# Key scalars moved from GpSimd to VectorE, gates made one item ahead, and a prefix item's first chunk without its key-state product

## What was changed

The sums of squares are scaled as they are taken (a quarter for keys, 128 for queries). VectorE adds the epsilon, takes the reciprocal and multiplies it in one operation with two rows of a table (minus an eighth of one plus the tanh, and its product with the remaining decay, made once at the start). GpSimd keeps one power for the root of the norm. The masked gates of the next item are made on GpSimd between its gate step 1 and the key norm. For the first chunk of a prefix item, whose state is zero, the key-state product and the right side are left out; the inverse multiplies the values, and the state is set rather than updated.

```diff
-            def key_scalars(s):
...
-                pool.tensor_tensor(rk, ss[:, NC:2 * NC], minus_half[:, 0:NC], ALU.pow).then_inc(S["scal_k"], 1)
...
+            def key_norms(s):
+
+                pool.tensor_tensor(sca[s.r][:, NK:NK + NC], ss[:, NC:2 * NC], plus_half[:, :], ALU.pow
+                                   )._wait_ge(S["ssk_eps"], s.n + 1).then_inc(S["nk_ready"], 1)
...
             def slot(a, s, v, d, c, o):
...
                 if full(c):
                     step(c, 0)
                     gates(c, 1)
-                if a is not None:
-                    masked_g(a)
                 if s is not None:
                     start_solver(s)
...
                 if full(c):
                     step(c, 1)
-                if a is not None:
-                    key_scalars(a)
+                if a is not None and a.n + 1 < ITEMS:
+                    masked_g(Item(a.n + 1))
+                if a is not None:
+                    key_norms(a)
                 if full(c):
                     step(c, 2)
...
+            def key_scalars(s):
+
+                cs = slice(s.half * NC, (s.half + 1) * NC)
+                need(dve, S["nk_ready"], s.n)
+                dve.tensor_scalar(ss[:, NC:2 * NC], sums[:, NC:2 * NC], EPS_NORM, None, ALU.add
+                                  )._wait_ge(S["ssk_ready"], s.n * NC + NC).then_inc(S["ssk_eps"], 1)
+                dve.reciprocal(rk2[:, :], ss[:, NC:2 * NC])._wait_ge(S["ssk_eps"], s.n + 1).then_inc(S["rk2_ready"], 1)
+                dve.tensor_tensor(sca[s.r][:, NAA:NAA + 4 * NC].rearrange("p (w h c) -> p w h c", w=2, h=2),
+                                  rk2[:, :].unsqueeze(1).unsqueeze(1).to_broadcast([P, 2, 2, NC]),
+                                  table[:, BETA:EXP_REST + 1:EXP_REST - BETA, cs, 2 * s.k:2 * s.k + 2].rearrange("p w c h -> p w h c"),
+                                  ALU.mult)._wait_ge(S["rk2_ready"], s.n + 1).then_inc(S["sc_ready"], 1)
...
             def right_side(c, j, h):
 
+                if not c.carried(j):
+                    return
...
             def state(c, j):
 
+                if not c.carried(j):
+
+                    dve.wait_ge(S["su_done"], c.n * NC + j + 1)
+                    dve.tensor_scalar(states[:, c.k, :], X[:, 0:2 * P], -1.0, None, ALU.mult).then_inc(S["s_upd"], 2)
+                    return
...
                 if d is not None:
                     right_side(d, 1, 0)
                     right_side(d, 1, 1)
+                if a is not None:
+                    key_scalars(a)
                 if s is not None:
                     solve(s, 13, 14)
...
             def states_in(c, j):
...
+                if not c.carried(j):
+                    need(pe, S["s_upd"], n * NU)
+                    return
                 ks = mm(X[:, 0:2 * P], kt[c.r][:, cs], states[:, c.k, :], start=True, stop=True)
...
```

More of the change, by code:

```diff
@@ L54 @@
 BETA, G_, EXP_G, EXP_REST, EXP_ALL = range(5)
-RQ, NK, NAA, EGQ, NAR = 0, NC, 2 * NC, 4 * NC, 6 * NC
+RQ, NK, EGQ, NAA, NAR = 0, NC, 2 * NC, 4 * NC, 6 * NC
 RING = 4
@@ L60, with carried_steps @@
 WC = KD * 2 * P + 2 * D
+def carried_steps(items):
+    return NC * items - (items - items // HALVES)
 class Item(NamedTuple):
@@ L112, in before, with carried, carried_step @@
         return of_prefix * (self.n - self.f) + of_full * self.f
+    def carried(self, j):
+        return self.full or j > 0
+    def carried_step(self, j):
+        return carried_steps(self.n) + j + (1 if self.full else 0)
     def part(self, i):
@@ L144, in adaln_block @@
         second_half = sb("second_half", [P, 1])
-        minus_half = sb("minus_half", [P, 8])
+        minus_half = sb("minus_half", [P, NC])
+        plus_half = sb("plus_half", [P, NC])
         prefix_flag = sb("prefix_flag", [P, 1])
@@ L196, in adaln_block @@
         sums = sb("sums", [P, 2 * NC])
-        rs = sb("rs", [P, 2 * NC])
-        rk2 = sb("rk2", [P, 3 * NC])
+        rk2 = sb("rk2", [P, NC])
         solve_tmp = sb("solve_tmp", [NU * NSB, SB * SB // 4 + SB])
@@ L255, in adaln_block @@
         th_ready silu_done kk_done kq_done kkm_ready kqm_ready qt_done ssq_ready ssk_ready
-        scal_k scal_q sc_ready scq_ready kt_done ktok_ready v_tr vs_ready lt_ready pt_ready
+        ssk_eps ssq_eps rk2_ready nk_ready rq_ready sc_ready scq_ready kt_done ktok_ready v_tr vs_ready lt_ready pt_ready
         lb_out lb_in tb_init solve_step tb_out t16_in
@@ L383, in _ @@
             setup(pool.memset(minus_half[:, :], -0.5))
+            setup(pool.memset(plus_half[:, :], 0.5))
             setup(pool.memset(ident[:, :], 0.0))
@@ L398, in _ @@
                 setup(pool.memset(m[:, :, :], 0.0))
-            setup(pool.memset(t64, 0.0))
-            setup(pool.memset(states[:, :, :], 0.0), True)
+            setup(pool.memset(t64, 0.0), True)
             assert issued[0] == POOL_SETUP
@@ L412, in _ @@
             pool.wait_ge(S["thb_ready"], 1)
-            pool.tensor_scalar(table[:, BETA, :, :], th_b[:, :, :], 0.5, 0.5, ALU.mult, ALU.add).then_inc(S["beta_ready"], 1)
+            pool.tensor_scalar(table[:, BETA, :, :], th_b[:, :, :], -0.125, -0.125, ALU.mult, ALU.add).then_inc(S["beta_ready"], 1)
             pool.wait_ge(S["beta_ready"], 1)
+            pool.wait_ge(S["exp_ready"], 2)
+            pool.tensor_tensor(table[:, EXP_REST, :, :], table[:, EXP_REST, :, :], table[:, BETA, :, :], ALU.mult
+                               ).then_inc(S["beta_ready"], 1)
             pool.wait_ge(S["g_ready"], 1)
-            pool.wait_ge(S["exp_ready"], 2)
             pool.wait_ge(S["in_small"], 16 * 5)
@@ L430, in masked_g @@
                 need(pool, S["ht_psum"], 2 * KD)
-                need(pool, S["d_done"], a.n * 2)
                 for h in range(2):
+                    need(pool, S["d_done"], (a.n - 1) * 2 + h + 1)
                     for c in range(NC):
@@ new lines, in key_norms, with query_scalars @@
+            def key_norms(s):
+                pool.tensor_tensor(sca[s.r][:, NK:NK + NC], ss[:, NC:2 * NC], plus_half[:, :], ALU.pow
+                                   )._wait_ge(S["ssk_eps"], s.n + 1).then_inc(S["nk_ready"], 1)
+            def query_scalars(s):
+                rq = sca[s.r][:, RQ:RQ + NC]
+                need(pool, S["o_ready"], (s.f - 1) * NC)
+                pool.wait_ge(S["ssq_ready"], s.f * NC + NC)
+                pool.tensor_scalar(ss[:, 0:NC], sums[:, 0:NC], 1.0, 4 * P * EPS_NORM, ALU.mult, ALU.add).then_inc(S["ssq_eps"], 1)
+                pool.wait_ge(S["ssq_eps"], s.f + 1)
+                pool.tensor_tensor(rq, ss[:, 0:NC], minus_half[:, :], ALU.pow).then_inc(S["rq_ready"], 1)
+                pool.wait_ge(S["rq_ready"], s.f + 1)
@@ L465, in key_scalars @@
                 cs = slice(s.half * NC, (s.half + 1) * NC)
                 for h in range(2):
[L467 to L489, removed]
+                    pool.tensor_tensor(sca[s.r][:, EGQ + h * NC:EGQ + (h + 1) * NC], rq,
@@ L554, in slot @@
                     gates(d, 0)
+            masked_g(Item(0))
             slots(slot)
@@ L628, in k_rows @@
                                )._wait_ge(S["kt_done"], n + 1).then_inc(S["ktok_ready"], 1)
-                need(act, S["scal_k"], n * 8)
+                need(act, S["ssk_eps"], n)
                 act.wait_ge(S["ktok_ready"], n + 1)
@@ L632, in k_rows @@
                     act.activation(squares[:, :, :], ktok[s.r][:, c, :].rearrange("p (a b) -> p a b", a=NC), ACT.Square,
-                                   accum_out=sums[:, NC + c:NC + c + 1]).then_inc(S["ssk_ready"], 1)
+                                   scale=0.5, accum_out=sums[:, NC + c:NC + c + 1]).then_inc(S["ssk_ready"], 1)
                     act.wait_ge(S["ssk_ready"], n * NC + c + 1)
@@ L643, in q_sums @@
                 act.wait_ge(S["qt_done"], s.f + 1)
-                need(act, S["scal_q"], s.f * 3)
+                need(act, S["ssq_eps"], s.f)
                 for c in range(NC):
                     act.activation(squares[:, :, :], PB[0][:, c * P:(c + 1) * P].rearrange("p (a b) -> p a b", a=NC), ACT.Square,
-                                   accum_out=sums[:, c:c + 1]).then_inc(S["ssq_ready"], 1)
+                                   scale=float(P) ** 0.5, accum_out=sums[:, c:c + 1]).then_inc(S["ssq_ready"], 1)
                     act.wait_ge(S["ssq_ready"], s.f * NC + c + 1)
@@ L652, in v_rows @@
                 n, r = s.n, s.r
-                need(act, S["r_ready"], (n - 3) * NU)
-                act.wait_ge(S["sc_ready"], n * 2 + 2)
+                need(act, S["r_ready"], 2 * carried_steps(n - 3))
+                act.wait_ge(S["nk_ready"], n + 1)
                 for c in range(NC):
@@ L710, in new_values @@
                 n = c.n
-                act.wait_ge(S["scal_k"], n * 8 + 8)
+                act.wait_ge(S["sc_ready"], n + 1)
                 need(act, S["su_done"], n * NC + j)
@@ L895, in _ @@
             dve.wait_ge(S["exp_ready"], 2)
+            dve.wait_ge(S["beta_ready"], 2)
```

(21 more changed lines are left out.)

## What the kernel has to compute

```python
def _l2norm(x, eps=EPS):                       # EPS = 1e-06
    return x * jax.lax.rsqrt(jnp.sum(x * x, axis=-1, keepdims=True) + eps)
...
q = _l2norm(q) * (1.0 / Dk ** 0.5)
k = _l2norm(k)
...
def step(state, inp):
    q_t, k_t, v_t, g_t, b_t = inp
    state = state * jnp.exp(g_t)[..., None, None]
    kv_pred = jnp.einsum('bhk,bhkv->bhv', k_t, state)
    delta = b_t[..., None] * (v_t - kv_pred)
    state = state + jnp.einsum('bhk,bhv->bhkv', k_t, delta)
    out_t = jnp.einsum('bhk,bhkv->bhv', q_t, state)
    return (state, out_t)
state0 = jnp.zeros((B, H, Dk, Dv), dtype=jnp.float32)
```

## Where the time went without the edit

| | |
|---|---|
| time before | 1186.54 us, median of 3 (1183.2 to 1186.65) |
| the profiled execution's own time, and its span | 1184.73 us, 1183.2 us |
| busy, share of the span | PE 88%, DVE 72%, ACT 67%, POOL 48% |
| one pair of items in the steady state, 582.06 to 644.92 us | 62.86 us: PE busy 58.43, DVE 52.05, ACT 48.29, POOL 35.43 |
| masked gates (L434, POOL) | 256 of 681 ns, 169.4 us |
| key-state products (L1398, PE) | 256 of 414 ns (two a chunk), 85.0 us |
| power of the key scalars (L456, POOL) | 1.02 to 1.04 us each |
| chain that ended last | PE 51%, POOL 21%, ACT 9%, issue 8%, DVE 7% |

### One profiled run, no edit

The page is one execution under the profiler, slowest core; times in us unless marked ns, Lnnn a source line. Parts: engine busy times, 40 slices in busy tenths (PEclk is TensorE's granted clock), DMA queues, the critical chain, the costliest instruction groups (busy, mean ns, idle before and its releaser), DMA issues.

```text
span 1183.2 us, 34649 instructions; the slowest of 8 cores (1170.8 to 1183.2 us)
## 1 busy us (share of the span) xinstructions
PE 1043.9 (88%) x11438; PEld 729.8 (62%) x11438; DVE 857.5 (72%) x2559; ACT 793.8 (67%) x2297; POOL 567.7 (48%) x1129
## 2 busy tenths in 40 slices
PE   5566999999999999999999999999999999888587
PEld 4333666666666666666666666666666666666335
DVE  3476878887888888887878787888788888642232
ACT  1454777787877787878777787878787878444210
POOL 3243336456464646564746464646546464422200
PEclk9777999999999999999999999999999999787779
DMA  4012121212112121211111212121211211130000
GB/s 137 1 28 51 33 52 31 47 33 50 35 33 50 34 50 34 49 33 37 26 48 34 50 34 50 31 51 30 50 34 33 51 34 33 16 128 24 1 1 18
DMA packets 144832, 47.19 MB, mean 40 GB/s; under 512 B 137328, under 2 KB 137584, under 8 KB 144272
## 3 DMA queue, kind: packets, MB, share of 16 engines
q1 hardware_dynamic: 144512, 44.46, 16.4%
q10 hardware_dynamic: 144, 0.52, 0.1%
HBM read 38.01 MB, written 6.95 MB: 38 GB/s over the span
## 4 chain that ended last, share of the span: by engine, by line
PE 51%; POOL 21%; ACT 9%; issue 8%; DVE 7%; DMA 2%; POOLq 1%; ACTq 0%; DVEq 0%; SPq 0%
PE pb L1241 12%; POOL gm L434 5%; PE pb L1249 5%; ACT squares L632 4%; PE x_ L1410 3%; PE j_ L1387 3%; POOL gt L515 3%; PE v_ L1307 3%; PE x_ L1422 3%; POOL rs L456 3%; PE x_ L1398 3%; PE pb L1270 2%; DVE lt L941 2%; PE y L1322 2%; PE q_ L1404 2%
## 5 line engine op out<-in xcount | busy, mean ns | idle before, releaser
L907 DVE SCALAR_TENSOR_TENSOR cv_th<-raw,conv_par,cv_th 128x512 f32<-128x512 f32 x336 | 255.7, 762 | 29.8 <-ACT cv_th L609 16.9
L1241 PE MATMUL pb<-ht,wa 128*128 128x512 f32 (+1 forms) x512 | 228.6, 571 | 6.2 <-ACT vs L656 6.2
L434 POOL TENSOR_SCALAR gm<-mask_incl,table 128x128 f32<-128x128 f32 x256 | 169.4, 681 | 0.0
L1241 PEld LDWEIGHTS pb<-ht,wa 128*128 128x128 f32 x512 | 91.0, 198 | 72.3 <-issue 70.0
L1012 DVE SCALAR_TENSOR_TENSOR states<-states,table,x_ 128x128 f32<-128x128 f32 x256 | 76.5, 338 | 80.4 <-PE x_ L1422 80.0
L968 DVE TENSOR_TENSOR solve_tmp<-blocks,tinv 64x15 f32<-64x15 f32 (+7 forms) x480 | 99.7, 208 | 25.0 <-POOL tinv L495 16.4
L608 ACT ACTIVATE raw<-pb 128x512 f32<-128x512 f32 x112 | 66.6, 595 | 72.5 <-PE pb L1241 71.8
L1003 DVE SCALAR_TENSOR_TENSOR rn<-x_,table,vs 128x128 f32<-128x128 f32 x256 | 79.7, 342 | 46.1 <-PE x_ L1398 46.0
L715 ACT ACTIVATE us_end<-x_,sca 128x128 f32<-128x128 f32 x256 | 80.0, 364 | 40.3 <-PE x_ L1410 38.8
L1422 PE MATMUL x_<-us_end,ktok 128*128 128x256 f32 x256 | 88.0, 426 | 20.4 <-ACT us L721 19.6
L515 POOL TENSOR_TENSOR gt<-ob,sg 128x256 f32<-128x256 f32 x64 | 63.1, 986 | 88.6 <-PE v_ L1317 86.6
(11 more groups left out here) (187 smaller groups left out, 2293.8 us busy)
## 6 DMA issues: line engine op xcount, KB each, us to landing
wa<-w_qkv SPq DMA_DIRECT2D x32, 512.0 KB, 4.2
wc<-w_c SPq DMA_DIRECT2D x16, 512.0 KB, 3.7
l_scratch<-lt SPq DMA_DIRECT2D x128, 32.0 KB, 1.6
t16t<-t_scratch SPq DMA_DIRECT2D x32, 128.0 KB, 2.4
blocks<-l_scratch SPq DMA_DIRECT2D x64, 32.0 KB, 2.1
t_scratch<-tinv SPq DMA_DIRECT2D x64, 32.0 KB, 1.9
cv_th<-w_gu SPq DMA_DIRECT2D x1, 2048.0 KB, 11.0
pt<-x SPq DMA_DIRECT2D x3, 512.0 KB, 12.0
```

Of the source, the lines that this page charges most:

```text
L434: pool.tensor_scalar(gm[:, unit(h, c), :], mask_incl[:, :], scalar_of(a, G_, c, h), 1.0, ALU.mult, ALU.mult).then_inc(S["gm_ready"], 1)
L907: dve.scalar_tensor_tensor(out=cv[:, i, :], in0=raw[:, i, TAIL - j:TAIL - j + TOK], scalar=conv_par[:, a.k, i, j:j + 1], in1=cv[:, i, :], ...
L1241: last = mm(PB[i % 2][:, 0:tokens.stop - tokens.start], wa[a.p][:, k, i * P:(i + 1) * P], ht[a.half][:, k, tokens], start=(k == 0), stop=( ...
```

## Forecast, written ahead of the run

TensorE's work and its 4.4 us of waits were taken to set a pair's 62.86 us. 1.1 + 0.2 - 0.2 = 1.1 us a pair, 16 pairs, 17 us, gave 1170 us, range 1158 to 1182 us.

## On the chip

Run time went down by 3.2%.

The kernel after takes 1147.87 us (median of 4; 1145.36 to 1149.26) against 1186.26 us: a ratio of 0.9679, 95% interval 0.9654 to 0.9705. In some executions cores of one die showed a lower granted clock (0.81 in place of 0.96 in one) and took longer; the ratios in this document, and the two times of the kernel with longer gates, leave these slow executions out.

What follows compares the result with a forecast made beforehand.

Steps and rivals of the forecast that it cites:

- The waits behind the prefix items' scalars: Slot with a prefix item in front: TensorE's waits of 0.82 and 0.26 us should go, 1.1 us a pair.
- The other slot: Full item's slot: GpSimd's gates and power, 6.7 us against 6.5, make the next output step 0.2 to 0.3 us later.
- The early gates: Masked gates made a slot earlier on GpSimd: TensorE's 0.19 us wait for them should go.
- The left-out product: Prefix item's first-chunk key-state product: frees about 0.43 us of TensorE, lost where TensorE waits for the later output step.
- The way to the other side: GpSimd's gates ahead of the power run later than counted: 1.5 us a pair delay, about 1193 us; slower, chance 0.09.

## Review

### Why the prediction was right in its direction and half short in its size

The main cause: the key scalars' ten small operations on GpSimd stood in a chain that set the pace of every pair of items, and moving them to VectorE broke it. With everything changed but the scalars left on GpSimd the kernel took 1182.4 us, no faster than before (ratio 1.0004). With the scalars moved alone it took 1152.67 us (0.974), and with the scalars moved and the product left out, but the gates in their old place, 1146.95 us (0.9697), as fast as the whole change at 1147.87 us (0.9679).

- **The waits behind the prefix items' scalars (counted 1.1 us a pair, 17 us in all): right in kind, somewhat high.** In the kernel after TensorE's waits for the state and for the output at this place are gone, 0.82 and 0.26 us in the pair that was read. With the full items' scalars put back on GpSimd, so that only the prefix items' are on VectorE, the kernel took 1174.45 us, 1.0% or 12 us below the kernel before, and that includes the left-out product. The pair that was read was one of the longer ones: pairs came at 62.05 and at some 62.9 us, and in one of the shorter TensorE waited at this place only 0.29 us for the output and not at all for the state.

- **The other slot gains nothing, since gates and power in front of the output step take 6.7 us in place of 6.5: this step failed.** It held two errors, and together they hid a gain of 24 us.

  The first is a size. The gates' 5.66 us were taken along to a new place, and there they took 3.70 us, so that the output step came after 4.7 us and not after 6.7. With 2.2 us of idle operations added behind the gates the kernel took 1168 to 1170 us: with gates of the length that was counted, the time would have come out close to the forecast.

  The second is what the slot was worth. The prediction took the 0.19 us that TensorE waited for the gates as all that GpSimd's lateness cost there. With the scalars alone moved to VectorE, TensorE's program is the one of the kernel before, and the two can be laid side by side, from the first value transposes of the full item to the first product with the gates of the next item. Before (it ends with the product at 650.69 us that waits 0.19 us for the gates):

```profile
633.21 0.63 PE L1293 MATMUL pb<-ident,vt 128*128 128x128 f32 x4 [1.01 <-ACT squares L646]
```

  With the scalars alone moved:

```profile
612.93 0.63 PE L1300 MATMUL pb<-ident,vt 128*128 128x128 f32 x4 [0.92 <-ACT squares L631]
...
629.23 1.02 PE L1256 MATMUL pb<-gm,mask_after 128*128 128x512 f32 x2
```

  That is 17.48 us before and 16.30 us with the scalars moved: TensorE lost 1.18 us a pair there, 19 us in 16 pairs, and only 0.19 us of it stands as a wait for the gates. The rest is spread over small delays, at the transposes of the output and behind them. The chain of waits of the kernel before shows what they go back to. Its pieces in order of time (start us, us, what), one pair:

```profile
443.27 0.41 ACT squares L632 x2
...
443.95 0.48 POOL ss L452
...
444.57 1.03 POOL rs L456
...
447.27 0.37 POOL sca L467 x2
...
448.17 0.83 POOL gt L515
...
451.40 1.03 POOL rs L482
...
453.25 1.89 POOL gt L515
...
457.99 5.31 POOL gm L434 x7
...
463.44 1.10 PE pb L1249 x2
```

  From the key squares of a full item to TensorE's product with the gates, 443.95 to 463.30 us, the chain holds GpSimd alone, apart from short stretches of issue. Its queue runs in order: scalars, output step, query scalars, output step, and the gates of the prefix item that comes next. With the full items' scalars put back on GpSimd, GpSimd took 3.84 us from the sums to the output step, TensorE waited 1.09 us there, and the kernel lost 2.0%, 24 us, of what the scalars' move had gained. That is the missing part of the gain. The idle operations above took back 21 us although VectorE kept its early scalars; so GpSimd's time ahead of the output step counts there, and not only how early VectorE has the scalars. (The idle operations also delay the one power left on GpSimd.) The two shares, 12 and 24 us, were measured in this order only: no run moves the full items' scalars alone.

- **The early gates (counted 0.19 us a pair): no gain, and a small loss.** With the gates made in their old place, the scalars moved and the product left out, the kernel took 1146.95 us, and the wait for them was gone all the same: they ended 1.8 us before TensorE took them. A pair of items was 59.67 us there and 60.18 us with the early gates; in the kernel's time this 0.5 us is not resolved.

- **The left-out product (counted 0.43 us and as lost): lost, behind the gates as forecast, but not in a wait for the output step.** With the product put back the kernel took 1149.04 us (0.9711, and the interval overlaps that of the whole change) and a pair 59.99 us, no more than the 60.18 us without it. Where the gates stay in their old place the product is worth 0.42 us a pair (60.09 and 59.67 us). What takes it back is seen in the trace: gates ahead of the power put GpSimd's output product right on VectorE's value product, and that and the step behind it take 1.32 us in place of 0.82. TensorE also waits longer for ScalarE's query sums without the product, 18.3 us over 12 slots in place of 11.2, but it does so with the gates in either place, so this wait does not explain the loss. No run changes the meeting of the two products alone.

- **The way to the other side (a delay of 1.5 us a pair from gates ahead of the power, 1193 us): its mechanism exists.** Lengthening the gates by 2.2 us cost some 21 us; at their true 3.70 us they cost about 0.5 us a pair, the size of the product.

### What to carry to other kernels

Where an in-order engine has a long run in the chain of waits, the last short wait at its end is not the price: here it was 0.19 us, and the stretch lost 1.18. Add idle operations to that engine's queue and see what they cost; what such a queue loses is then priced by a run and not by one wait. Tiny dependent operations are the first to move, since ten of them cost 3.8 to 4.2 us here on GpSimd, and three on VectorE 0.6 us. An operation's duration belongs to the place where it was measured; moving it beside other work changes it, here by a third, and it can change the other engine's operation too.

### What the runs showed of the hardware

A masked gate on GpSimd (128x128, one input) took 363 ns at the least and 370 ns as the median in the kernel after, where most run beside other VectorE work than the convolution's 512-wide products; before, where most run beside those, the median was 797 ns. By the tile's own rows of the two kernels (minimum/median/maximum ns), before and after:

```profile
L434 POOL TENSOR_SCALAR gm<-mask_incl,table x256: 367/797/2108, 40.2 to 994.7; 128x128 f32<-128x128 f32 x128
```

```profile
L449 POOL TENSOR_SCALAR gm<-mask_incl,table x256: 363/370/2282, 39.0 to 933.5; 128x128 f32<-128x128 f32 x128
```

The Trainium skill, "SBUF — State Buffer", section "Who interferes with whom", says that a VectorE instruction with two inputs in SBUF contends with a GpSimd instruction that reads SBUF. The trace agrees for GpSimd: the convolution's products are such instructions, and the gates take twice as long beside them. VectorE's products of the convolution paid little: they have a mean of 762 ns before and 755 ns after. VectorE can pay as well: its value product, which also reads two inputs from SBUF, took 1.19 us in place of 0.69 where GpSimd's output product had started 0.08 us before it.

A power on four elements per partition took 1.02 us on GpSimd as the median, before and after, 2.8 times a gate of 128 elements per partition at its median after.
